# A conditioned convolution and mixing kernel: another order on SyncE's queue, wider waits on TensorE, another walk through ScalarE's output

## The chip, the core and the metric

The kernel runs on one core of a Trainium2 chip. The metric is device time in microseconds (us), the median of several runs. Five engines work side by side: TensorE (PE, with its weight loads shown apart as PEld), VectorE (DVE), ScalarE (ACT), GpSimd (POOL) and SyncE (SP), which here does nothing but issue DMAs. Each engine works through its own instructions in order, and semaphores tie them together.

## What is computed

64 samples of 128 channels by 2048 positions pass two residual layers. The first adds a grouped convolution (4 groups of 32 channels, 9 taps) and a per-channel term; the second adds a product with a 128 by 128 matrix that is mixed for each sample out of 8 matrices.

```python
def layer0(x, c, weight, c_weight, bias):
    out = lax.conv_general_dilated(x, weight, window_strides=(1,), padding=[(4, 4)], feature_group_count=4)
    return out + (c @ c_weight.T)[:, :, None] + bias[None, :, None]

def layer1(x, e, W0, b0, W1, b1, W2, b2, weight, bias_k):
    h = gelu(gelu(e @ W0 + b0) @ W1 + b1)
    att = softmax(h @ W2 + b2)
    agg_w = einsum('bk,koi->boi', att, weight[..., 0])
    return einsum('boi,bih->boh', agg_w, x) + (att @ bias_k)[:, :, None]

x = x + layer0(x, ...)
x = x + layer1(x, ...)
```

## The kernel before

A sample is named `(n, k)`: round `n` of 16, `k` of 4. `after(s, d)` is the sample `d` places on, `buf(s)` is 0 or 1 by turns, and nearly every tile exists twice. `done(s, each, lag)` is the count that a semaphore has reached when the sample `lag` places from `s` is through. `pipeline` calls an engine's `slot(s)` for each sample: the first round written out, rounds 1 to 14 in a loop of four slots, the last written out with two slots more. A slot is the time in which TensorE does one sample's worth of work.

The positions of a sample are dealt into 4 phases of 512 (position 4n+q is element n of phase q), and all numbers are split into a high and a low part. One sample goes through these stations:

- SP, `load` (L224): `x_in`, 1 MB, from HBM. It waits until ACT has read the same buffer two samples ago (`x_split_ph`).
- ACT, `split_phases` (L418): `x_ph` from `x_in`, reading every fourth element.
- DVE, `round_x` and `rest_x` (L480, L486): `x_hi`, `x_lo`.
- PE, `conv_step` (L357): 36 steps for each of four row groups of the array, into four banks of PSUM.
- ACT `round_y` (L428) and DVE `rest_y` (L497): `y_hi` and `y_lo`, one bank each call. A bank is free for the next sample once its `y_lo` is made, and the first conv step of that bank waits for that (L354).
- PE, `mix_step` (L377): 12 steps for each phase `r`, into the other four banks, with the sample's matrix `mix_rep`. These follow the conv steps: row group `t` runs four steps (LAG) behind row group `t-1`, so phase `r` of a sample starts 36+4r steps into the next slot and ends 48+4r steps in. A slot has 48 steps for each row group.
- ACT, `take_z` (L439), twice a sample: two banks at a time into `z_out`, with the bias added. It raises `z_read`.
- SP, `store` (L255): `z_out`, 1 MB, to HBM.

The matrix of a sample comes on another way. POOL (`mix_matrix`, L588 to L611) sums the eight matrices with the sample's weights into `mix_parts`; it starts when the `z_out` of four samples before has been taken, and before L608 it waits until `mix_parts` of two samples before has been stored (`mix_stored`). SP stores it to `mix_dram` (`store_mix`, L235, 128 KB), waits for the landing (`mix_stored`) and then loads it back four times over, once for each row group, into `mix_rep` (`load_mix`, L247, 4 times 128 KB). All four must have landed (`mix_loaded`) before PE's first mix step of that sample.

All these DMAs go through SP's one queue, in the order of its slot:

```python
            def slot(s):
                load_mix(s)
                store_mix(after(s, 1))
                store(after(s, -2))
                load(after(s, AHEAD))
```

with AHEAD = 4. ACT's order in slot `s` is `take_z` of sample s-2 (two calls), `split_phases` of s+2, and four calls of `round_y` of s; DVE's is x of s+1, then four `rest_y` of s.

Of the kernel before, what the change touches and what calls it, by code (L numbers as in the profile page):

```python
# [12 lines left out]
PH = 4  # L13
# [3 lines left out]
AHEAD = 4  # L17
# [3 lines left out]
def after(sample, lag):  # L21
    n, k = sample
    return n + (k + lag) // U, (k + lag) % U
# [7 lines left out]
def done(sample, each=1, lag=0):  # L31

    n, k = sample
    return n * (U * each) + (k + 1 + lag) * each


def buf(sample):
    return sample[1] % 2
# [8 lines left out]
def at_least(eng, sem, value):  # L47
    if isinstance(value, int) and value <= 0:
        return
    eng.wait_ge(sem, value)  # L50


def cond_resid_kernel(nc, x, cond, bias, conv_w, ctx_w, w0, b0, w1, b1, w2, b2, mix_w, mix_b, out):
    NS, C, T = x.shape
# [12 lines left out]
    with ExitStack() as stack:  # L67
# [26 lines left out]
        z_out = two(sb, "z_out", [P, T])  # L94
# [47 lines left out]
        z_ps = ps[:, G:G + PH, :]  # L142
# [50 lines left out]
        def is_sample(s, b):  # L193
            return isinstance(s[0], int) and number(s) == b
# [14 lines left out]
        @block.sync  # L209
        def _(sp):  # L210
            def ahead(*values):

                for v in values:
                    if not isinstance(v, int):
                        sp.compute_val(v)
                return values

            def load(s):
                if not exists(s):
                    return  # L220
                b, taken = ahead(number(s), done(s, lag=-2))

                at_least(sp, x_split_ph, taken)
                sp.dma_start(x_in[buf(s)][:, :], x[b, :, :]).then_inc(x_loaded[buf(s)], DMA)  # L224

            def store_mix(s):

                if not exists(s):
                    return
                b = buf(s)  # L230
                made, taken = ahead(done(s), DMA * G * uses(s))
                sp.wait_ge(mix_made, made)

                at_least(sp, mix_loaded[b], taken)
                sp.dma_start(mix_dram[b][:, :, :], mix_parts[b][:, :, :].bitcast(F32)).then_inc(mix_stored[b], DMA)  # L235

            def load_mix(s):

                if not exists(s):
                    return  # L240
                b = buf(s)
                stored, mixed = ahead(DMA * (uses(s) + 1), done(s, PH, lag=-2))
                sp.wait_ge(mix_stored[b], stored)

                at_least(sp, z_ready, mixed)
                for r in range(PH):
                    sp.dma_start(mix_rep[b][Q * r:Q * r + Q, :, :, :].bitcast(F32).rearrange("c g h o -> c g (h o)"),  # L247
                                 mix_dram[b].rearrange("(g c) h o -> c g (h o)", g=G)).then_inc(mix_loaded[b], DMA)

            def store(s):  # L250
                if not exists(s):
                    return
                b, read = ahead(number(s), done(s, 2))
                sp.wait_ge(z_read, read)
                sp.dma_start(out[b, :, :], z_out[buf(s)][:, :]).then_inc(z_stored[buf(s)], DMA)  # L255

            sp.dma_start(cw_nat[:, :, :], conv_w[:, :, :]).then_inc(conv_w_loaded, DMA)
            load((0, 0))
            for to, of in (
                (cond_nat[:, :], cond[:, :]),  # L260
                (ctxw_nat[:, :], ctx_w[:, :]),
                (w0_sb[:, :], w0[:, :]),
                (cols[:, 0:1], bias.rearrange("(c a) -> c a", a=1)),
                (cols[:, 1:2], b0.rearrange("(c a) -> c a", a=1)),
                (cols[:, 2:3], b1.rearrange("(c a) -> c a", a=1)),
                (mixb_sb[:, :], mix_b[:, :]),
                (w1_sb[:, :], w1[:, :]),
                (w2_sb[:, :], w2[:, :]),
                (b2_sb[:, :], b2.rearrange("(a k) -> a k", a=1)),
                (mixw_nat[:, :, :], mix_w.rearrange("k o i a -> o k (i a)")),  # L270
            ):
                sp.dma_start(to, of).then_inc(weights_loaded, DMA)
            load((0, 1))
            load((0, 2))
            load((0, 3))

            store_mix((0, 0))

            def slot(s):
                load_mix(s)  # L280
                store_mix(after(s, 1))
                store(after(s, -2))
                load(after(s, AHEAD))

            pipeline(sp, slot)
            sp.wait_ge(z_stored[0], DMA * (NS // 2))
            sp.wait_ge(z_stored[1], DMA * (NS // 2))

        @block.tensor
        def _(pe):  # L290
# [71 lines left out]
            def mix_step(s, r, i):  # L362

                if not exists(s):
                    return
                rows = slice(Q * r, Q * r + Q)
                if i == 0:
                    if is_sample(s, NS - 1):
                        pe.wait_ge(y_lo_made, done(s, G))
                    if r == 0:  # L370
                        pe.wait_ge(mix_loaded[buf(s)], DMA * G * (uses(s) + 1))
                    if r % 2 == 0:

                        at_least(pe, z_read, done(s, 2, lag=-2) + r // 2 + 1)
                g, term = i // 3, i % 3
                h, yy = ((0, y_hi), (1, y_hi), (0, y_lo))[term]
                mm = pe.matmul(z_ps[:, r, :], mix_rep[buf(s)][rows, g, h, :], yy[buf(s)][rows, g, :],  # L377
                               start=i == 0, stop=i == MIX - 1)
                if i == MIX - 1:
                    mm.then_inc(z_ready, 1)  # L380
# [29 lines left out]
        @block.scalar  # L410
        def _(act):
            def split_phases(s):
                if not exists(s):
                    return
                act.wait_ge(x_loaded[buf(s)], DMA * (uses(s) + 1))

                at_least(act, x_lo_made, done(s, lag=-2))
                nc.scalar.activation(x_ph[buf(s)][:, :, :], x_in[buf(s)][:, :].rearrange("c (n q) -> c q n", q=PH),  # L418
                                     ACT.Copy).then_inc(x_split_ph, 1)

            def round_y(s, g):
                if not exists(s):
                    return
                act.wait_ge(y_ready, done(s, G, lag=-1) + g + 1)

                if g == 0:
                    at_least(act, z_ready, done(s, PH, lag=-2))
                nc.scalar.activation(y_hi[buf(s)][:, g, :], y_ps[:, g, :], ACT.Copy).then_inc(y_hi_made, 1)  # L428

            def take_z(s, h):  # L430
                if not exists(s):
                    return
                act.wait_ge(z_ready, done(s, PH, lag=-1) + 2 * h + 2)
                if h == 0:
                    act.wait_ge(par_made, done(s))

                    at_least(act, z_stored[buf(s)], DMA * uses(s))
                pair = slice(2 * h, 2 * h + 2)
                nc.scalar.activation(z_out[buf(s)][:, :].rearrange("c (n q) -> c n q", q=PH)[:, :, pair],  # L439
                                     z_ps[:, pair, :].rearrange("c q n -> c n q"),  # L440
                                     ACT.Identity, bias=par[s[1]][:, NK:NK + 1]).then_inc(z_read, 1)

            def copy(o, i):
                return nc.scalar.activation(o, i, ACT.Copy)

            split_phases((0, 0))
            copy_taps(act, (2, 3), copy)
            act.wait_ge(wt_split, 1)
            act.wait_ge(cw_cleared, 1)
            for r in range(PH):  # L450
                copy(cw_hi[:, r:r + K, Q * r:Q * r + Q], wt_hi[:, :, :].bitcast(F32)).then_inc(cw_hi_placed, 1)
            split_phases((0, 1))

            act.wait_ge(weights_loaded, DMA * 11)
            act.wait_ge(mlp_mm, 1)
            nc.scalar.activation(h1[:, :], ps[:, 5, 0:NS], ACT.Gelu, bias=cols[:, 1:2]).then_inc(mlp_act, 1)
            act.wait_ge(mlp_mm, 2)
            nc.scalar.activation(h2[:, :], ps[:, 5, 0:NS], ACT.Gelu, bias=cols[:, 2:3]).then_inc(mlp_act, 1)
            act.wait_ge(soft, 3)
            nc.scalar.activation(expd[:, :], logit[:, :], ACT.Exp, bias=ntop[:, 0:1]).then_inc(mlp_act, 1)  # L460

            def slot(s):
                take_z(after(s, -2), 0)
                take_z(after(s, -2), 1)
                split_phases(after(s, 2))

                for g in range(G):
                    round_y(s, g)

            pipeline(act, slot)  # L470
# [171 lines left out]
```

## Time and profile before

| what | value |
|---|---|
| time, median of 3 runs | 765.69 us (764.83 to 766.96) |
| the profiled execution: its time / its span | 765.69 us / 763.9 us |
| busy: PE, PEld | 739.5 us (97%), 702.7 us (92%) |
| busy: ACT, POOL, DVE | 557.0 us (73%), 440.6 us (58%), 413.8 us (54%) |
| DMA, mean over the span | 232 GB/s |
| granted TensorE clock, tenths of full speed in 40 slices | 8, 7, 8 in the first three, 9 or more in the other 37 |

The span runs from the first to the last instruction; the time of the execution has 1.8 us around it. The profile names for each group of instructions what ended the idle time before it, and for each DMA the time from its issue to its landing. In the timeline a DMA's row stands at its issue on SP's queue (SPq), and the duration there is that of issuing.

### The profile page before, as it was taken

Reading aid. Unit: us, or ns where it says so; the run is one execution under the profiler, and the core shown is the slowest. Engines: PE = TensorE matmul, PEld = TensorE weight load, DVE = VectorE, ACT = ScalarE, POOL = GpSimd, SP = SyncE. Lnnn points to the kernel's source line nnn. Section 1 sums busy time; section 2 is a strip of 40 time slices with the busy share of each in tenths; the row PEclk is TensorE's granted clock in tenths of the full one; section 3 lists DMA queues with packets and bytes.
Section 4 is the critical chain, followed back from the end, with each engine's and each line's share of the span. In section 5 each row is a group of like instructions: output and inputs, shape, how many; then the busy total and the mean of one; then the engine's idle time right before and its main releaser. Section 6 shows DMA issues by size and latency. Waiting matters only on the chain.

```text
span 763.9 us, 29144 instructions
## 1 busy us (share of the span) xinstructions
PE 739.5 (97%) x12347; PEld 702.7 (92%) x12347; DVE 413.8 (54%) x410; ACT 557.0 (73%) x460; POOL 440.6 (58%) x589
## 2 busy tenths in 40 slices
PE   3969999999999999999999999999999999999997
PEld 2749999999999999999999999999999999999996
DVE  4355666456555655654565556456555645654541
ACT  5426787777777777777777787787788777777843
POOL 1079997665565566556556655655665565556510
PEclk8789999999999999999999999999999999999999
DMA  6116987766676676667667766766776676677534
GB/s 222 46 35 188 296 292 264 275 240 233 248 277 238 224 271 239 239 242 281 239 224 265 252 237 235 284 236 226 259 263 234 233 280 239 227 255 266 189 120 179
DMA packets 66824, 177.43 MB, mean 232 GB/s; under 512 B 7850, under 2 KB 50418, under 8 KB 50418
## 3 DMA queue, kind: packets, MB, share of 16 engines
q1 hardware_dynamic: 66802, 177.10, 65.6%
q8 instruction: 18, 0.29, 0.2%
q14 instruction: 4, 0.03, 0.0%
HBM read 101.57 MB, written 75.50 MB: 232 GB/s over the span
## 4 chain that ended last, share of the span: by engine, by line
PE 95%; DMA 1%; POOL 1%; DVE 1%; ACT 1%; issue 0%; SPq 0%
PE ps L357 76%; PE ps L377 18%; DMA x_in<-in_x_dram 1%; POOL mix_prod L598 1%; ACT x_ph L418 0%; DMA mix_rep<-mix_dram 0%; DVE x_lo L486 0%; POOL mix_prod L593 0%; PE ps L333 0%; DMA mix_dram<-mix_parts 0%; PE ps L316 0%; DVE cw_lo L513 0%; SPq L247 0%; ACT z_out L439 0%; DVE x_hi L480 0%
## 5 line engine op out<-in xcount | busy, mean ns | idle before, releaser
L357 PE MATMUL ps<-x_hi,cw_hi 32*128 32x512 f32 x3072 | 648.2, 392 | 10.1 <-DVE x_lo L486 7.4
L357 PE MATMUL ps<-x_lo,cw_hi 32*128 32x512 f32 x3072 | 648.0, 392 | 0.0
L357 PE MATMUL ps<-x_hi,cw_lo 32*128 32x512 f32 x3072 | 647.7, 392 | 0.0
L357 PEld LDWEIGHTS ps<-x_hi,cw_hi 32*128 32x128 f32 x3072 | 498.6, 185 | 17.4 <-issue 10.7
L357 PEld LDWEIGHTS ps<-x_lo,cw_hi 32*128 32x128 f32 x3072 | 499.4, 185 | 6.7 <-issue 0.8
L357 PEld LDWEIGHTS ps<-x_hi,cw_lo 32*128 32x128 f32 x3072 | 500.1, 185 | 5.6 <-issue 0.6
L497 DVE TENSOR_TENSOR y_lo<-ps,y_hi 128x512 fp32r<-128x512 f32 x256 | 177.0, 692 | 312.8 <-ACT y_hi L428 311.8
L377 PE MATMUL ps<-y_hi,mix_rep 32*128 32x512 f32 x2048 | 337.9, 387 | 3.5 <-DMA mix_rep<-mix_dram 3.5
L377 PE MATMUL ps<-y_lo,mix_rep 32*128 32x512 f32 x1024 | 285.8, 386 | 0.0
L377 PEld LDWEIGHTS ps<-y_hi,mix_rep 32*128 32x128 f32 x2048 | 254.7, 184 | 12.8 <-DMA mix_rep<-mix_dram 3.9
L418 ACT ACTIVATE x_ph<-x_in 128x2048 f32<-128x2048 f32 x64 | 250.2, 3910 | 4.6 <-DMA x_in<-in_x_dram 4.6
L428 ACT ACTIVATE y_hi<-ps 128x512 fp32r<-128x512 f32 x256 | 153.4, 599 | 121.4 <-PE ps L357 121.4
L439 ACT ACTIVATE z_out<-ps,par 128x1024 f32<-128x1024 f32 x128 | 153.6, 1200 | 62.9 <-PE ps L377 62.9
L377 PEld LDWEIGHTS ps<-y_lo,mix_rep 32*128 32x128 f32 x1024 | 188.0, 184 | 4.5
L588 POOL COPY par<-table 128x9 f32 (+1 forms) x64 | 41.0, 641 | 257.2 <-ACT z_out L439 217.1
L486 DVE TENSOR_TENSOR x_lo<-x_ph,x_hi 128x2048 fp32r<-128x2048 f32 x64 | 149.5, 2336 | 2.2
L598 POOL TENSOR_TENSOR mix_prod<-mix_prod 128x512 f32<-128x512 f32 (+1 forms) x128 | 136.5, 1066 | 10.0
L593 POOL TENSOR_TENSOR mix_prod<-mixw_t,par 128x512 f32<-128x512 f32 x128 | 132.7, 1058 | 5.2
L480 DVE CAST x_hi<-x_ph 128x2048 fp32r<-128x2048 f32 x64 | 79.9, 1249 | 0.1
L605 POOL TENSOR_TENSOR mix_f<-mix_sum_f,ident 128x128 f32<-128x128 f32 x64 | 32.5, 507 | 5.0
L601 POOL TENSOR_TENSOR mix_sum_f<-mix_prod 128x128 f32<-128x128 f32 x64 | 32.5, 507 | 5.0
L611 POOL TENSOR_TENSOR mix_parts<-mix_f,mix_parts 128x128 fp32r<-128x128 f32 x64 | 31.6, 494 | 5.0
(68 smaller groups left out, 80.6 us busy)
## 6 DMA issues: line engine op xcount, KB each, us to landing
x_in<-in_x_dram SPq DMA_DIRECT2D x64, 1024.0 KB, 4.9
out_dram<-z_out SPq DMA_DIRECT2D x64, 1024.0 KB, 4.2
mix_rep<-mix_dram SPq DMA_DIRECT2D x256, 128.0 KB, 2.5
mix_dram<-mix_parts SPq DMA_DIRECT2D x64, 128.0 KB, 2.2
mixw_nat<-in_L_cond_weight_dram SPq DMA_DIRECT2D x1, 512.0 KB
cw_nat<-in_L_cond_weight_dram SPq DMA_DIRECT2D x1, 144.0 KB, 2.2
w_sb<-in_L_cond_W_dram SPq DMA_DIRECT2D x2, 64.0 KB
ctxw_nat<-in_L_cond_c_weight_dram SPq DMA_DIRECT2D x1, 64.0 KB
```

The lines of the kernel that those rows point to most:

```text
L357: mm = pe.matmul(y_ps[:, g, :], w[rows, m, :], x_at(xx[buf(s)], rows, m), start=i == 0, stop=i == CONV - 1)
L377: mm = pe.matmul(z_ps[:, r, :], mix_rep[buf(s)][rows, g, h, :], yy[buf(s)][rows, g, :], start=i == 0, stop=i == MIX - 1)
L418: nc.scalar.activation(x_ph[buf(s)][:, :, :], x_in[buf(s)][:, :].rearrange("c (n q) -> c q n", q=PH), ACT.Copy).then_inc(x_split_ph, 1)
L428: nc.scalar.activation(y_hi[buf(s)][:, g, :], y_ps[:, g, :], ACT.Copy).then_inc(y_hi_made, 1)
L439: nc.scalar.activation(z_out[buf(s)][:, :].rearrange("c (n q) -> c n q", q=PH)[:, :, pair], z_ps[:, pair, :].rearrange("c q n -> c n q"), ...
L480: nc.vector.tensor_copy(x_inner(x_hi[buf(s)]), x_ph[buf(s)][:, :, :]).then_inc(x_hi_made, 1)
L486: nc.vector.tensor_tensor(x_inner(x_lo[buf(s)]), x_ph[buf(s)][:, :, :], x_inner(x_hi[buf(s)]).bitcast(F32), ALU.subtract).then_inc(x_lo_ma ...
L497: nc.vector.tensor_tensor(y_lo[buf(s)][:, g, :], y_ps[:, g, :], y_hi[buf(s)][:, g, :].bitcast(F32), ALU.subtract).then_inc(y_lo_made, 1)
L588: nc.gpsimd.tensor_copy(par[s[1]][:, :], table[:, number(s), :]).then_inc(par_made, 1)
L593: nc.gpsimd.tensor_tensor(mix_prod[:, ks, :], mixw_t[:, ks, :], par[s[1]][:, ks].unsqueeze(2).broadcast_to([P, NK // 2, P]), ALU.mult).the ...
L598: nc.gpsimd.tensor_tensor(mix_prod[:, 0:half, :], mix_prod[:, 0:half, :], mix_prod[:, half:2 * half, :], ALU.add).then_inc(mix_sum, 1)
L601: nc.gpsimd.tensor_tensor(mix_sum_f[:, :], mix_prod[:, 0, :], mix_prod[:, 1, :], ALU.add).then_inc(mix_sum, 1)
```

## The change

Three edits, and nothing else.

On SP the slot's four actions stand in another order, `store_mix` is that of sample s in place of s+1, and the single `store_mix((0, 0))` ahead of the loop goes. On PE the wait for `y_lo_made` of the whole sample, which only the last sample had, stands before the first mix step of every sample, and the wait for `z_read` stands at all four phases in place of phases 0 and 2, with the same values. On ACT, `take_z` walks through the same two banks bank by bank, in place of two elements (one of each bank) at a time.

```diff
@@ sync
-            store_mix((0, 0))
-
             def slot(s):
+                load(after(s, AHEAD))
+                store_mix(s)
+                store(after(s, -2))
                 load_mix(s)
-                store_mix(after(s, 1))
-                store(after(s, -2))
-                load(after(s, AHEAD))
@@ tensor, mix_step
                 if i == 0:
-                    if is_sample(s, NS - 1):
+                    if r == 0:
                         pe.wait_ge(y_lo_made, done(s, G))
-                    if r == 0:
                         pe.wait_ge(mix_loaded[buf(s)], DMA * G * (uses(s) + 1))
-                    if r % 2 == 0:
-
-                        at_least(pe, z_read, done(s, 2, lag=-2) + r // 2 + 1)
+
+                    at_least(pe, z_read, done(s, 2, lag=-2) + r // 2 + 1)
@@ scalar, take_z
-                nc.scalar.activation(z_out[buf(s)][:, :].rearrange("c (n q) -> c n q", q=PH)[:, :, pair],
-                                     z_ps[:, pair, :].rearrange("c q n -> c n q"),
+                nc.scalar.activation(z_out[buf(s)][:, :].rearrange("c (n q) -> c q n", q=PH)[:, pair, :], z_ps[:, pair, :],
                                      ACT.Identity, bias=par[s[1]][:, NK:NK + 1]).then_inc(z_read, 1)
```

In a compiled slot of SP's loop (a slot of even samples; the names' last digit is the buffer), before:

```order
L247 DMA mix_rep0<-mix_dram0 32x4x256 [waits z_ready,mix_stored0]
L247 DMA mix_rep0<-mix_dram0 32x4x256 x3
L215 ISA
L235 DMA mix_dram1<-mix_parts1 128x256 [waits mix_loaded1,mix_made]
L215 ISA
L255 ISA [waits z_read]
L255 DMA out_dram<-z_out0 128x2048
L215 ISA
L224 ISA [waits x_split_ph]
L224 DMA x_in0<-in_x_dram 128x2048
```

and with the change, the same slot:

```order
L224 ISA [waits x_split_ph]
L224 DMA x_in0<-in_x_dram 128x2048
L215 ISA
L235 DMA mix_dram0<-mix_parts0 128x256 [waits mix_loaded0,mix_made]
L215 ISA
L255 ISA [waits z_read]
L255 DMA out_dram<-z_out0 128x2048
L215 ISA
L247 DMA mix_rep0<-mix_dram0 32x4x256 [waits z_ready,mix_stored0]
L247 DMA mix_rep0<-mix_dram0 32x4x256 x3
```

The load of x has moved from the slot's end to its head, and the load of `mix_rep0` now waits for the store of `mix_dram0` that stands in the same slot, with both 1 MB transfers ahead of it in the queue.

On PE, where the first mix step of a sample stands in the loop, before:

```order
L357 MATMUL ps<-x_lo0,cw_hi 128x512
L371 ISA
L50 ISA [waits mix_loaded1]
L377 MATMUL ps<-y_hi1,mix_rep1 128x512 [waits z_read]
L357 MATMUL ps<-x_lo0,cw_hi 128x512
```

and with the change:

```order
L355 MATMUL ps<-x_lo0,cw_hi 128x512
L367 ISA
L368 ISA [waits y_lo_made]
L50 REGISTER_ALU [waits mix_loaded1]
L373 MATMUL ps<-y_hi1,mix_rep1 128x512 [waits z_read]
L355 MATMUL ps<-x_lo0,cw_hi 128x512
```

One waiting instruction more stands ahead of the first mix matmul; the added waits of phases 1 and 3 ride on their matmuls.

## Rows read from the trace of the kernel before

**Rows 1.** Busy time by engine in one slot of the middle.

```profile
core 0: us, PE busy (x) PEld busy (x) DVE busy (x) ACT busy (x) POOL busy (x), PEclk, DMA share, GB/s
387.60:398.70 11.10, 11.10 (x197) 10.67 (x193) 6.17 (x7) 8.58 (x8) 6.58 (x9) 1.00 0.71 248
```

**Rows 2.** Waits: who waited for whom, total us, times, longest.

```profile
PE ps L377 <- DMA mix_rep<-mix_dram: 3.5, 1, 3.5
```

**Rows 3.** Timeline of ACT: start, duration, what, idle before.

```profile
385.27 1.20 ACT L439 ACTIVATE z_out<-ps,par 128x1024 f32<-128x1024 f32 x1 [0.29 <-PE ps L377]
387.15 1.20 ACT L439 ACTIVATE z_out<-ps,par 128x1024 f32<-128x1024 f32 x1 [0.68 <-PE ps L377]
388.23 3.91 ACT L418 ACTIVATE x_ph<-x_in 128x2048 f32<-128x2048 f32 x1
392.72 0.60 ACT L428 ACTIVATE y_hi<-ps 128x512 fp32r<-128x512 f32 x1 [0.58 <-PE ps L357]
```

**Rows 4.** Timeline of SP's queue in the same slot: issues.

```profile
387.20 1.74 SPq L247 DMA_DIRECT2D mix_rep<-mix_dram  x4
...
392.30 0.34 SPq L224 DMA_DIRECT2D x_in<-in_x_dram  x1
```

**Rows 5.** Timeline of weight loads: the next slot's first mix step.

```profile
403.40 0.18 PEld L377 LDWEIGHTS ps<-y_hi,mix_rep 32*128 32x128 f32 x1
```

**Rows 6.** Forms of instructions: count, busy us, mean ns of one.

```profile
L418 ACT ACTIVATE x_ph<-x_in 128x2048 f32<-128x2048 f32 x64 | 250.2, 3910 | 4.6 <-DMA x_in<-in_x_dram 4.6
L439 ACT ACTIVATE z_out<-ps,par 128x1024 f32<-128x1024 f32 x128 | 153.6, 1200 | 62.9 <-PE ps L377 62.9
L552 DVE TENSOR_TENSOR aggb_prod<-aggb_prod,table 128x512 f32<-128x512 f32 x1 | 0.7, 693 | 0.0
L508 DVE TENSOR_TENSOR wt_lo<-wt_f,wt_hi 128x288 fp32r<-128x288 f32 x1 | 0.5, 459 | 0.0
L456 ACT ACTIVATE h<-ps,cols 128x64 f32<-128x64 f32 x1 | 0.3, 314 | 0.0
L557 DVE TENSOR_TENSOR table<-agg_b,ctx_c 128x64 f32<-128x64 f32 x1 | 0.3, 275 | 0.0
```

**Rows 7.** The page's DMA issues: count, KB each, median us from issue to landing.

```profile
x_in<-in_x_dram SPq DMA_DIRECT2D x64, 1024.0 KB, 4.9
out_dram<-z_out SPq DMA_DIRECT2D x64, 1024.0 KB, 4.2
mix_rep<-mix_dram SPq DMA_DIRECT2D x256, 128.0 KB, 2.5
mix_dram<-mix_parts SPq DMA_DIRECT2D x64, 128.0 KB, 2.2
```

**Rows 8.** Timeline of SP's queue in the first slots: issues with others ahead.

```profile
58.70 1.11 SPq L224 DMA_DIRECT2D x_in<-in_x_dram  x1
60.66 1.74 SPq L247 DMA_DIRECT2D mix_rep<-mix_dram  x4
...
84.64 0.44 SPq L255 DMA_DIRECT2D out_dram<-z_out  x1
...
87.65 2.00 SPq L247 DMA_DIRECT2D mix_rep<-mix_dram  x4
...
94.52 0.38 SPq L255 DMA_DIRECT2D out_dram<-z_out  x1
...
98.33 1.75 SPq L247 DMA_DIRECT2D mix_rep<-mix_dram  x4
```

**Rows 9.** Landing of the x issued at 58.70 (us after issue).

```profile
x_in<-in_x_dram SPq DMA_DIRECT2D x1, 1024.0 KB, 6.0
```

**Rows 10.** Landing of the fourth mix_rep issued by 62.40, 89.65 and 100.08.

```profile
mix_rep<-mix_dram SPq DMA_DIRECT2D x1, 128.0 KB, 4.7
...
mix_rep<-mix_dram SPq DMA_DIRECT2D x1, 128.0 KB, 7.2
...
mix_rep<-mix_dram SPq DMA_DIRECT2D x1, 128.0 KB, 5.5
```

**Rows 11.** Timeline of POOL in the same slot as rows 3.

```profile
394.57 0.47 POOL L608 TENSOR_TENSOR mix_parts<-mix_sum_f,ident 128x128 fp32r<-128x128 f32 x1
```

## The prediction

> **What bounds the kernel now.** I read the waits first, then one slot of the middle, engine by engine. TensorE is busy for the whole of a slot: 11.10 of 11.10 us at full clock [rows 1], and of all its waits only one is for the matrix of a sample, 3.5 us, once, at the first sample [rows 2]. So a slot is 11.1 us long because TensorE has 48 steps in it for each row group, 0.231 us a step, and nothing else matters while it arrives in time. ACT works 8.58 us of a slot, POOL 6.58, DVE 6.17, and the DMA engines 71% [rows 1]. The change touches no matmul. What has to be asked is which arrival it brings close to its deadline.
>
> Three times carry the argument, all of one slot. ACT takes z of sample s-2 in two calls, at 385.27 and 387.15, and the phases of sample s+2 from 388.23 for 3.91 us [rows 3]. That end releases the load of x at 392.30, the last action of SP's slot; the `mix_rep` loads of sample s went out at its head, at 387.20 [rows 4]. TensorE first needs that matrix at 403.40 [rows 5]. Before, the fourth load is issued by 388.94 and lands in about 2.5 us [rows 4, 7], at 391.4: 12 us early.
>
> **SP's new order.** In the new slot the x load stands first. It waits for `x_split_ph`, so everything behind it waits for ACT's end too: the store of the matrix, the store of z, and the four `mix_rep` loads, which also wait until the matrix store of the same slot has landed. The chain is now x issue, x transfer, matrix store, landing, loads, landing, and it must fit between x issue and 403.40. That budget was not used by anything before: 403.40 - 392.30 = **11.1 us** with ACT as it is.
>
> What it costs depends on whether transfers on this queue go past each other. They don't, by the rows of the start: an x load issued at 58.70 lands after 6.0 us, at 64.7 [rows 8, 9]; the `mix_rep` loads issued from 60.66, two us behind it, would land by 64.5 (fourth issue at 61.97, plus 2.5) if they went past, and the fourth lands after 4.7, at 66.7 [rows 8, 10], 2.0 us after x. I take it that each transfer is served behind those ahead of it.
>
> Lower end of the chain: x lands after 4.9 [rows 7], the matrix store behind it about 0.3 later (out takes 4.2 and the small store 2.2 us for 896 KB more or less, so 128 KB cost 0.29 and 1 MB 2.3 [rows 7]), that is 5.2; four loads on an empty queue take 1.3 to the fourth issue and 2.5 to its landing, 3.8 together [rows 4, 7]: 9.0 us. With z's 1 MB ahead of the loads: 4.9 + 0.3 + 2.3 + 2.0 = 9.5. Whole groups of one out, one x and four `mix_rep` loads, queued together in the start, took longer: from 94.52 to the landing of the fourth load at 99.65 + 5.5 = 105.1 it is 10.6 us (four issues take the row's 1.75, so the fourth starts three quarters in), from 84.64 to 89.15 + 7.2 = 96.35 it is 11.7 [rows 8, 10]. If transfers did go past each other it would be 0.5 to the store's issue, 2.2, and 3.8: 6.5. The new slot puts the same transfers in one queue, reads beside writes, so the groups are the nearest rows, the less loaded one above all. I take **10.6**, with 6.5 and 11.7 as ends. With ACT unchanged this would just fit into 11.1.
>
> The z store goes out about 1 us after x, at 393.3 in place of 389.7, and is due two slots later; nothing. On POOL, L608 of the sample two on comes at 394.57 [rows 11] and waits for the matrix store to land, which is now 392.3 + 5.2 = 397.5. That is 3 us of waiting for the two last operations of POOL's 6.58 us; they end by 399, and the next sample's start, which is released by the next `take_z`, is at 399.6. What POOL makes there is due a slot later. The cover is just enough, and a miss of some us would still be hidden. At the start the first x load of the loop is no longer held behind POOL; since TensorE waits there for the matrix, nothing comes of that.
>
> **ACT's new walk.** Each `take_z` writes 1024 elements, until now in pairs of neighbours, from now on every fourth element alone. The reading becomes contiguous. Now it takes 1200 ns [rows 6]. The same engine reading every fourth element of `x_in` takes 3910 ns for 2048 [rows 6], 1.8 to 1.9 ns each. Is a strided write as dear as a strided read? ACT has no row of one. DVE has: L557 writes one column of nine, 64 elements in 275 ns; its contiguous sisters take 693 for 512 and 459 for 288 [rows 6], so 1.04 ns an element and 0.16 fixed, which makes 226 for 64. The strided write costs (275 - 160)/64 = 1.8 ns an element. I take 1.83 for ACT too, and about 0.25 for the fixed part of a call (314 ns for 64 elements in L456 [rows 6]): 0.25 + 1.87 = **2.12 us** a call. The ends are 1.2, no price at all, and 2.2, from 1.91 ns an element.
>
> The page "ScalarE: Activation LUTs" of the Trainium skill, section "What ACT_TABLE_LOAD costs", has an ACTIVATE with a pointer as bias at 280 ns plus 0.833 ns an element whatever it does, which is an estimate of 1133 ns for a call here. The row of `x_ph` speaks against it, since the same rule gives 1892 ns without a pointer where 3910 were measured. "SBUF — State Buffer", section "Door 1: The DMA port swizzle (why `[64,N]` ≈ `[32,N]`)", states that full rate needs two hits in each 16-byte line, which the pairs have and the new walk has not.
>
> On ACT: the first call ends at 387.39, the second runs to 389.4 to 389.5 in place of 388.35 (calls overlap by 0.12 [rows 3]), and in slots where the two start closer together it is 1.2 late. So `split_phases` and the x issue are 1.1 us late, and the **budget is 10.0 us**. The conv result of bank 0, at 392.72 [rows 3], then waits some 0.6 for ACT, and its `y_lo` is done about 394.7; TensorE wants the bank at 392.6 + 12 steps = 395.3. That still fits, up to a `take_z` of 2.4 us. ACT's slot grows to 8.58 + 1.84 = 10.4 us of 11.1.
>
> **The sum.** Chain 10.6 against budget 10.0 leaves 0.6 us by which the matrix is late. The delay runs in a circle over two slots: mix steps of s, z, ACT, x issue, queue, mix steps of s+2. Two slots therefore take 22.2 + 0.6, and one 11.4. Loads of x exist for 60 slots, and the matrices of samples 3 to 59 hang on this: 57 x 0.3 = 17.1. At the end the last `take_z` is about 1.1 later and the last store with it. The profiled execution took 765.7 with a span of 763.9, the same as the median: 765.7 + 17.1 + 1.1 = **784 us**.
>
> **TensorE's waits.** `y_lo` of sample s is complete 24 steps before, as the conv step of bank 3 already waited for it, and phases 1 and 3 wait for values that phases 0 and 2 have had. None can block. As instructions they cost nothing while the queue holds matmuls ahead; if the engine were bound by its dispatch, 384 instructions in 11.1 us [rows 1] make 29 ns each, and three more in 61 slots 5.3 us.
>
> **Rivals.**
> 1. *The chain fits after all.* Calls of 2.12 us, but the matrix lands within 10.0, as 9.5 from single transfers would have it. Then nothing stalls and only the tail is left: 765.7 + 1.1 = 767, not slower than can be told. It decides at a landing 10.0 us behind the x issue. For it: the group at 94.52 still had a neighbour ahead of it. Against: two whole groups are above 10.
> 2. *The strided write is free.* Calls of 1.2 us, budget 11.1, chain 10.6: no stall, 765.7. (The page on ScalarE named above would have it so.) For it: no ACT row of a strided write. Against: read and write cost 1.8 on DVE. Should the chain be 11.7 then, 0.3 a slot again.
> 3. *The waits cost dispatch*: 765.7 + 5.3 = 771, on top of whichever.
> 4. *Faster by over 0.3%*: it would need the 3.5 us of rows 2 to go, which hang on POOL's first matrix, not on SP.
>
> **Chances.** Forecast 0.57. Rival 1: 0.23. Rival 2: 0.15, of which 0.03 slower by the long chain. Rival 3 alone: 0.02. Rival 4: 0.03. Slower by over 0.3% (2.3 us, about what a measurement of this kernel can tell from no change): 0.57 + 0.03 + 0.02 = 0.62. Same: 0.23 + 0.12 = 0.35. Faster: 0.03. The range goes from rival 2, 765, to a chain of 11.35, which makes (11.35 - 10.0)/2 x 57 + 1.1 = 40 us: 805. Beyond it lies some 0.07 for the long group, and 0.03 for faster.
>
> **What would show it.** `take_z` at 2.1 us or at 1.2. In SP's timeline x first, `mix_rep` some 5.3 us behind it; landings of `mix_rep` well over 2.5. In TensorE's waits a new line `ps` on `mix_rep` with some 57 times and 0.3 us each; the slot at 11.4 in place of 11.1. A line of `y_lo` or `z_read` there instead would make the step on ACT's lateness wrong; landings of 2.5 behind a running z store would make the queue wrong.

## The result, and the profile after

The changed kernel takes **811.58 us** (median of 4 runs, 810.05 to 813.57), the kernel before, beside it on the same chip, 765.97 us (4 runs). The ratio is 1.060, with a 95% interval of 1.057 to 1.0625: 46 us slower where 18 were forecast, and 7 us above the upper end of the range. The profiled execution took 808.3 us with a span of 806.5.

From the page of the changed kernel, busy time, chain, the groups and the DMA issues (columns as in [rows 6, 7]):

```profile
PE 755.8 (94%) x12347; PEld 669.2 (83%) x12347; DVE 411.4 (51%) x410; ACT 644.6 (80%) x460; POOL 448.7 (56%) x589
...
DMA 33%; PE 28%; ACT 21%; issue 9%; SPq 6%; DVE 1%; POOL 1%; ACTq 1%
...
L435 ACT ACTIVATE z_out<-ps,par 128x1024 f32<-128x1024 f32 x128 | 257.1, 2117 | 24.8 <-PE ps L373 24.8
...
L603 POOL TENSOR_TENSOR mix_parts<-mix_sum_f,ident 128x128 fp32r<-128x128 f32 x64 | 72.9, 1139 | 228.5 <-DMA mix_dram<-mix_parts 228.5
...
x_in<-in_x_dram SPq DMA_DIRECT2D x64, 1024.0 KB, 6.4
out_dram<-z_out SPq DMA_DIRECT2D x64, 1024.0 KB, 8.1
mix_rep<-mix_dram SPq DMA_DIRECT2D x256, 128.0 KB, 3.0
mix_dram<-mix_parts SPq DMA_DIRECT2D x64, 128.0 KB, 6.2
```

`take_z` went from 1200 ns [rows 6] to 2117. The same bytes land later: x after 6.4 us in place of 4.9, z after 8.1 in place of 4.2, the small matrix store behind x after 6.2 [rows 7]. The chain that ended last, TensorE's before, now runs for most of the time through DMAs and ACT.

Waits of TensorE, of its weight loads and of POOL (total us, times, longest):

```profile
PE ps L373 <- DMA mix_rep<-mix_dram: 24.3, 33, 3.0
...
PEld ps L373 <- issue: 48.3, 54, 3.4
...
POOL mix_parts L603 <- DMA mix_dram<-mix_parts: 228.5, 56, 4.8
```

Before, TensorE waited once for a matrix [rows 2]. Now its matmuls do 33 times, and the weight loads of the mix steps stand still 54 times. The two lines show one and the same kind of standstill, at the matmul and at the weight load ahead of it, so they are not to be added.

Timeline of SP's queue over two slots of the middle (start, duration of the issue, what):

```profile
402.64 0.36 SPq L224 DMA_DIRECT2D x_in<-in_x_dram  x1
403.18 0.34 SPq L235 DMA_DIRECT2D mix_dram<-mix_parts  x1
403.80 0.34 SPq L255 DMA_DIRECT2D out_dram<-z_out  x1
409.29 1.74 SPq L247 DMA_DIRECT2D mix_rep<-mix_dram  x4
413.69 0.36 SPq L224 DMA_DIRECT2D x_in<-in_x_dram  x1
...
420.46 1.74 SPq L247 DMA_DIRECT2D mix_rep<-mix_dram  x4
425.99 0.36 SPq L224 DMA_DIRECT2D x_in<-in_x_dram  x1
```

and the chain of waits in the same stretch:

```profile
398.60 3.88 ACT x_ph L414
402.64 0.36 SPq L224
403.18 6.09 DMA mix_dram<-mix_parts
...
410.61 3.29 DMA mix_rep<-mix_dram
414.01 0.49 PE ps L373
```

This is one turn of the circle. `split_phases` ends, x goes out at 402.64, the matrix store behind it lands at 409.27, the fourth load goes out at 410.61 and lands at 413.90, and TensorE's mix steps start at 414.01. From there to the x issue that closes the turn, at 425.99, it is 11.98 us. The turn takes 23.35 us in place of 22.2. TensorE is busy for 22.61 of a stretch of that length, taken 1.2 us later:

```profile
403.80:427.15 23.35, 22.61 (x388) 20.34 (x384) 12.41 (x12) 19.90 (x14) 14.11 (x19) 1.00 0.74 237
```

(columns: stretch; its length, then busy time and instructions of PE, PEld, DVE, ACT and POOL; granted clock, DMA share, GB/s). The clock is full; what is lost is waiting.

**Where the 42.6 us of span lie.** In every kernel SP issues x once a slot, so the x issues are a ruler. The last one and the one 44 before it stand, in the kernel before and then in the changed one, at

```profile
214.56 0.34 SPq L224 DMA_DIRECT2D x_in<-in_x_dram  x1
...
703.40 0.34 SPq L224 DMA_DIRECT2D x_in<-in_x_dram  x1
```

```profile
226.28 0.36 SPq L224 DMA_DIRECT2D x_in<-in_x_dram  x1
...
742.85 0.36 SPq L224 DMA_DIRECT2D x_in<-in_x_dram  x1
```

The 44 slots between them grew from 488.8 to 516.6 us, by 27.7 or **0.63 a slot**; what lies ahead of them grew by 11.7, of which 16 slots at 0.63 make 10; and what follows, from 60.5 to 63.6, by 3.1. Between the medians it is 45.6, as the profiled execution of the changed kernel is 3 us under its median. The next section uses the same ruler.

### The profile page after: what moved, and what is told of

It reads as the page before. It is cut to its first block, busy times and chain, and to the rows that moved or that the text cites. A ratio compares the mean times of both kernels' runs of the same rounds, so it can differ in the third digit from the quotient of the medians.

```text
span 806.5 us, 29186 instructions
## 1 busy us (share of the span) xinstructions
PE 755.8 (94%) x12347; PEld 669.2 (83%) x12347; DVE 411.4 (51%) x410; ACT 644.6 (80%) x460; POOL 448.7 (56%) x589
## 4 chain that ended last, share of the span: by engine, by line
DMA 33%; PE 28%; ACT 21%; issue 9%; SPq 6%; DVE 1%; POOL 1%; ACTq 1%
DMA mix_dram<-mix_parts 21%; PE ps L373 14%; ACT x_ph L414 14%; PE ps L355 13%; DMA mix_rep<-mix_dram 11%; ACT z_out L435 7%; SPq L247 4%; SPq L224 1%; DMA x_in<-in_x_dram 1%; POOL mix_prod L593 1%; DVE x_lo L481 0%; POOL mix_prod L588 0%; PE ps L331 0%; ACTq L50 0%; ACTq L67 0%
## 5 line engine op out<-in xcount | busy, mean ns | idle before, releaser
L355 PE MATMUL ps<-x_hi,cw_hi 32*128 32x512 f32 x3072 | 668.7, 395 | 10.3 <-DVE x_lo L481 7.7
L355 PE MATMUL ps<-x_lo,cw_hi 32*128 32x512 f32 x3072 | 668.7, 395 | 0.0
L355 PE MATMUL ps<-x_hi,cw_lo 32*128 32x512 f32 x3072 | 667.8, 395 | 0.0
L355 PEld LDWEIGHTS ps<-x_hi,cw_hi 32*128 32x128 f32 x3072 | 476.8, 185 | 26.7 <-issue 10.9
L355 PEld LDWEIGHTS ps<-x_lo,cw_hi 32*128 32x128 f32 x3072 | 478.2, 185 | 17.4 <-issue 1.2
L355 PEld LDWEIGHTS ps<-x_hi,cw_lo 32*128 32x128 f32 x3072 | 477.6, 185 | 13.9 <-issue 0.6
L373 PE MATMUL ps<-y_hi,mix_rep 32*128 32x512 f32 x2048 | 348.3, 391 | 28.4 <-DMA mix_rep<-mix_dram 24.3
L435 ACT ACTIVATE z_out<-ps,par 128x1024 f32<-128x1024 f32 x128 | 257.1, 2117 | 24.8 <-PE ps L373 24.8
L603 POOL TENSOR_TENSOR mix_parts<-mix_sum_f,ident 128x128 fp32r<-128x128 f32 x64 | 72.9, 1139 | 228.5 <-DMA mix_dram<-mix_parts 228.5
L583 POOL COPY par<-table 128x9 f32 (+1 forms) x64 | 14.3, 224 | 61.4 <-DVE table L552 38.8
```

The costliest lines, as they stand in the source:

```text
L355: mm = pe.matmul(y_ps[:, g, :], w[rows, m, :], x_at(xx[buf(s)], rows, m), start=i == 0, stop=i == CONV - 1)
L603: nc.gpsimd.tensor_tensor(mix_parts[buf(s)][:, 0, :], mix_sum_f[:, :], ident[:, :], ALU.add).then_inc(mix_hi_made, 1)
```

## The experiments

All runs are of the one core, each beside the kernel before on the same chip (765.2 to 766.0 us in the batches). "Loop" is the mean of the last 44 slots, "ahead" the time of the x issue in front of them, "after it" what follows the last x issue.

| kernel | time, us | ratio (95%) | loop | ahead | after it |
|---|---|---|---|---|---|
| before | 765.97 | | 11.11 | 214.6 | 60.5 |
| the change | 811.58 | 1.060 (1.057 to 1.0625) | 11.74 | 226.3 | 63.6 |
| SP's order alone | 785.95 | 1.026 (1.023 to 1.028) | 11.42 | 220.8 | 61.8 |
| ACT's walk alone | 770.62 | 1.006 (1.004 to 1.009) | 11.11 | 215.5 | 65.0 |
| PE's waits alone | 766.74 | 1.001 (1.000 to 1.002) | 11.11 | 214.1 | 60.4 |
| change without PE's waits | 813.94 | 1.062 (1.060 to 1.064) | 11.85 | 227.4 | 66.8 |
| z store last | 770.25 | 1.007 (1.005 to 1.009) | 11.11 | 216.8 | 61.8 |
| x load last | 771.58 | 1.007 (1.005 to 1.009) | 11.11 | 216.3 | 65.0 |
| matrix store ahead of x | 808.53 | 1.056 (1.052 to 1.060) | 11.68 | 225.4 | 66.8 |
| matrix stored a slot ahead | 772.94 | 1.010 (1.008 to 1.012) | 11.11 | 218.8 | 63.0 |
| z store first | 772.63 | 1.010 (1.007 to 1.013) | 11.11 | 216.4 | 63.7 |
| z store on ACT's queue | 790.58 | 1.033 (1.031 to 1.035) | 11.16 | 227.0 | 69.4 |
| change with one more ACT call | 829.30 | 1.084 (1.081 to 1.086) | 12.11 | 231.2 | 63.3 |
| ACT's walk, last two samples in pairs | 765.69 | 0.999 (0.998 to 1.000) | 11.11 | 214.1 | 59.8 |

None is faster than the kernel before.

### The three parts, each by itself

SP's order alone: the kernel before with the hunk of the diff under `sync`.

> Only SP's new order; ACT's walk and TensorE's waits as before. Theory (a circle over two slots: z on ACT, x issue, queue, matrix, mix steps): the chain from x issue to the last mix_rep landing is as in the changed kernel, 11.3 to 11.5 us, the budget is back at 11.1, so 0.2 to 0.4 us is missing in two slots, 0.1 to 0.2 in one: 772 to 778 us, take_z at 1.2 us. Rival (the order of the queue costs the same whatever ACT does, as the DMA engines are slower in it): a loss of 30 to 45, near 800. Rival (the order alone fits): 766.

It took 785.95 us, above the 772 to 778 expected, and its loop 11.42. The chain was longer than its budget even without ACT's part, which the prediction held for just short enough. Its chain of waits:

```profile
403.33 0.36 SPq L224
403.87 6.66 DMA mix_dram<-mix_parts
...
411.86 3.37 DMA mix_rep<-mix_dram
415.35 0.49 PE ps L375
...
426.41 0.36 SPq L224
```

From x issue to the fourth landing it is 11.90 us; the turn takes 23.08. In the mean of the loop, at 22.84 a turn, the chain is 0.2 us shorter.

ACT's walk alone: the kernel before with the hunk under `scalar`.

> Only take_z walks bank by bank. Both theories: take_z at 2.12 us, slot of 11.1 us as before, since mix_rep is loaded at the head of SP's slot and lands 12 us early; 767 us, the tail alone longer by about 1.1. Rival (ACT's lateness reaches TensorE by y_lo and the bank, or POOL, by the start of the next matrix): a slot over 11.1 and 770 or more.

It took 770.62 us where 767 was expected. The loop is untouched at 11.11; the loss stands behind the last x issue, 65.0 in place of 60.5 us. Windows of 2 us there, first of this kernel, then of the kernel before at the same place of the program (columns as above):

```profile
751.30:753.30 2.00, 2.00 (x23) 1.66 (x18) 0.96 (x2) 1.71 (x2) 0.00 (x0) 1.00 0.00 0
753.30:755.30 2.00, 1.55 (x8) 0.94 (x7) 0.00 (x0) 2.00 (x2) 0.00 (x0) 0.84 0.00 0
755.30:757.30 2.00, 2.00 (x16) 1.58 (x13) 0.00 (x0) 0.64 (x1) 0.00 (x0) 0.50 0.31 131
757.30:759.30 2.00, 2.00 (x21) 1.81 (x21) 0.00 (x0) 0.00 (x0) 0.00 (x0) 0.50 0.93 393
```

```profile
751.90:753.90 2.00, 2.00 (x17) 1.66 (x14) 0.45 (x1) 1.36 (x2) 0.00 (x0) 1.00 0.00 0
753.90:755.90 2.00, 2.00 (x26) 1.73 (x26) 0.00 (x0) 0.99 (x1) 0.00 (x0) 1.00 0.13 57
```

The last sample has no conv steps of a next one beside its mix steps. Two calls of 2.1 us in a row keep the banks from TensorE, which does 8 matmuls in two microseconds (1.55 busy); then the granted clock falls from 1.00 to 0.50, that is from 2.4 to 1.2 GHz, and the last steps run at half speed. Before, the same steps ran at 1.00.

The clock does not fall behind this pause in every run. Here is the same place of "z store last" (below), which has the same walk and the same loop time:

```profile
753.66:755.66 2.00, 1.60 (x11) 1.02 (x7) 0.18 (x1) 2.00 (x2) 0.00 (x0) 1.00 0.00 0
755.66:757.66 2.00, 2.00 (x16) 1.67 (x19) 0.00 (x0) 1.66 (x1) 0.00 (x0) 1.00 0.00 0
```

The pause is there (1.60 busy), the clock stays at 1.00, and 61.8 us follow the last x issue. So of the 4.5 us at the end some 1.3 belong to the longer calls and the pause, and some 3.2 to the clock. The profiled execution of the full change kept its clock too (1.62 busy, then 1.00), and the one of the change without PE's waits did not (1.62 busy, then 0.65 and 0.50; 66.8 us after the last x issue, against 63.6). What decides it no run here shows.

PE's waits alone (hunk under `tensor`), and the change without them.

> Only the added waits on TensorE. Theory: every value waited for was reached long before, no cost: 766 us within 1. Rival (each waiting instruction costs dispatch, 29 ns and three in a slot): 771.

> The changed kernel with TensorE's waits as before. Theory: the same as the changed kernel, 810 to 813 us. Rival (the waits carry part of the loss): clearly lower, 806 or less.

766.74 and 813.94 us. The waits cost nothing that can be told.

### What makes the chain long

The z store behind the loads, in the changed kernel:

```diff
                 store_mix(s)
-                store(after(s, -2))
                 load_mix(s)
+                store(after(s, -2))
```

> The changed kernel, but in SP's slot the store of z stands behind the four mix_rep loads (load, store_mix, load_mix, store). Theory (the long chain is the queue's service in order, and z's 1 MB ahead of the loads is part of it): x, matrix store and the four loads alone, 5 to 6.5 us to the store's landing and 3.8 behind it, 9 to 10.3 against a budget of 10.0; stalls of 0.15 a slot at most, 770 to 780 us. What x's landing shows beside: about 5 us if in the changed kernel (6.4) it was slowed by the z store that is written at the same time, still 6.4 if a transfer that meets an idle queue is slow by itself. Rival (the place of x at the head is what costs, z's store passes beside it): 805 or more.

770.25 us, with no standstill in the loop. From the page:

```profile
x_in<-in_x_dram SPq DMA_DIRECT2D x64, 1024.0 KB, 5.1
out_dram<-z_out SPq DMA_DIRECT2D x64, 1024.0 KB, 4.3
mix_rep<-mix_dram SPq DMA_DIRECT2D x256, 128.0 KB, 2.5
mix_dram<-mix_parts SPq DMA_DIRECT2D x64, 128.0 KB, 4.9
```

Taking z's store out from between the matrix store and the loads did two things: the loads no longer queue behind it, and **x, which stands ahead of it in the queue, lands 1.3 us sooner** (5.1 in place of 6.4), and the matrix store with it.

The z store first, so that it is nearly through when x goes out:

```diff
             def slot(s):
+                store(after(s, -2))
                 load(after(s, AHEAD))
                 store_mix(s)
-                store(after(s, -2))
                 load_mix(s)
```

> The changed kernel, but z's store stands ahead of the x load (store, load, store_mix, load_mix): it needs only take_z, not the split, and goes out some 3.9 us ahead of x. Theory: it is over before x starts, so x lands after 5, the matrix store at 5.6, the loads at 9.4 against a budget of 10.0: no stall, 770 to 771. Rival (the matrix round trip behind x alone is too long): 780 or more.

772.63 us; x lands after 5.2, the matrix store after 4.9, `mix_rep` after 2.6, and z, issued at 402.02, 3.4 us ahead of x, after 4.3. The loop is 11.11. So x is stretched by a 1 MB write that runs beside it for its whole length, as it does when issued 1.2 us behind. Whether a write issued just ahead of x would do the same is not shown: in none of these loops does one stand so close ahead of it, and in the loop of the kernel before, with z issued 2.6 us ahead, x lands after 4.9 [rows 7].

The x load last, in its old place, with the rest of the new order:

```diff
             def slot(s):
-                load(after(s, AHEAD))
                 store_mix(s)
                 store(after(s, -2))
                 load_mix(s)
+                load(after(s, AHEAD))
```

> The changed kernel, but the x load stands last again (store_mix, store, load_mix, load), while the matrix is still stored in the slot in which it is loaded. Theory: the matrix store no longer hangs on ACT's split and goes out as soon as POOL has made it, the loads follow z's store early in the slot, no stall: 770 to 771 us, as with ACT's new walk alone. Rival (the store and the load of the matrix in one slot is what costs, wherever x stands): over 790.

771.58 us, loop 11.11: the new place of the matrix store beside its loads does no harm without x ahead of them.

The matrix stored a slot ahead, as before the change, with x at the head:

```diff
                 load(after(s, AHEAD))
-                store_mix(s)
-                store(after(s, -2))
                 load_mix(s)
+                store_mix(after(s, 1))
+                store(after(s, -2))
```

> The changed kernel, x still at the head of SP's slot, but the matrix loaded in a slot is the one stored in the slot before (load, load_mix(s), store_mix(s+1), store). Theory: the loads go right behind x, landing 5 to 6.5 plus 2 us after its issue, 7 to 8.5 against 10.0; no stall, 770 to 771. Rival (x at the head alone costs): over 790.

772.94 us, loop 11.11. Its loads land after 5.4 us, behind x, but need no landing of a store first, and go out at once:

```profile
407.87 0.34 SPq L224 DMA_DIRECT2D x_in<-in_x_dram  x1
408.43 1.94 SPq L247 DMA_DIRECT2D mix_rep<-mix_dram  x4
```

So they have landed some 7.6 us after x's issue, within the budget.

The matrix store ahead of x, so that its landing is early and the loads follow both 1 MB transfers without a wait:

```diff
             def slot(s):
-                load(after(s, AHEAD))
                 store_mix(s)
+                load(after(s, AHEAD))
                 store(after(s, -2))
                 load_mix(s)
```

> The changed kernel, but the matrix store stands ahead of the x load (store_mix, load, store, load_mix). It lands while SP waits for ACT, so the four loads are issued some 1.2 us behind x instead of 6.7. Theory of service in order: they still go behind x and z, landing 10.3 to 11 us behind the x issue against a budget of 10.0; 780 to 800 us, mix_rep landings of 7 to 9 us. Rival (only the round trip of the matrix store costs; loads pass the large transfers): mix_rep lands about 3 us after its issue, no stall, 770 to 771.

808.53 us, as slow as the change, and slower than either theory said. From its page and its SP timeline:

```profile
mix_rep<-mix_dram SPq DMA_DIRECT2D x256, 128.0 KB, 8.2
```

```profile
400.05 0.36 SPq L224 DMA_DIRECT2D x_in<-in_x_dram  x1
400.69 0.34 SPq L255 DMA_DIRECT2D out_dram<-z_out  x1
401.24 2.59 SPq L247 DMA_DIRECT2D mix_rep<-mix_dram  x4
...
412.19 0.36 SPq L224 DMA_DIRECT2D x_in<-in_x_dram  x1
```

128 KB issued within a microsecond or two of 2 MB take 8.2 us to land, as long as z takes (8.4), where they take 2.5 alone [rows 7]. The loads do not go past the large transfers ahead of them. The Trainium skill has this in "DMA: Bandwidth & Descriptors", section "Queues, rings and completion order": on each DMA engine the descriptors of a ring are consumed in order, though a later one may finish its write before an earlier one. The trace agrees, with those 8.2 us. So the chain here (x, z, loads), 11.3 us from the x issue at 400.05 to the fourth landing, is about as long as the change's (x, landing, loads), though it has no wait in it.

In the first slots the order of landing is not that of the queue. In the kernel before, the x issued at 95.17 and the first of the four loads issued from 98.33 take

```profile
x_in<-in_x_dram SPq DMA_DIRECT2D x1, 1024.0 KB, 9.1
...
mix_rep<-mix_dram SPq DMA_DIRECT2D x1, 128.0 KB, 4.4
```

so the load lands at 102.7, 1.6 us ahead of the x in front of it.

The z store taken off SP's queue and issued by ACT on its own, behind `split_phases`:

```diff
                 store_mix(s)
-                store(after(s, -2))
                 load_mix(s)
@@ scalar, slot
                 split_phases(after(s, 2))
+                store(after(s, -2))
```

> The changed kernel, but the store of z is issued by ACT behind its split_phases, at the same time as the x load but on ACT's own DMA queue; SP's slot is load, store_mix, load_mix. Theory (two parts of z's store cost: its write slows the read of x beside it, and in one queue it stands ahead of the four loads): the second goes, the first stays and grows, since the two large transfers now share the engines from the start. x lands after 6.5 to 8, the chain is 11 to 12 us, no gain worth naming: 800 to 820. Rival (only the place ahead of the loads costs): x lands after 5, the loads in 2.5 to 3, 770 to 775.

790.58 us, and not for the reason expected. ACT's sequencer issued the store while the call ahead of it still ran:

```profile
402.70 3.86 ACT L406 ACTIVATE x_ph<-x_in 128x2048 f32<-128x2048 f32 x1
403.10 0.34 ACTq L437 DMA_DIRECT2D out_dram<-z_out  x1
```

3.6 us ahead of x. So it was through early, x landed after 5.1 and the loop kept 11.16. The 23 us lie ahead of the loop (12.4) and behind it (8.9), where rounds are written out. In the last one TensorE was busy for 12.29 of 15 us:

```profile
725.00:740.00 15.00, 12.29 (x185) 11.14 (x184) 5.54 (x7) 9.25 (x8) 6.81 (x11) 0.89 0.47 155
```

There the third and the fourth load of a matrix were issued at 725.40 and 725.88, just behind ACT's z store at 725.16, and the fourth landed after 5.2 us, at 731.1. TensorE's mix steps started at 731.2, after a stretch of 4 us (728 to 732) in which it was busy for 1.28, and over the next 4 us the mean granted clock was 0.57. Up to the x issue at 226.99 its matmuls wait five times for a matrix, 9.8 us in all, where the kernel before waits once, 3.5 [rows 2]. Why the matrices come late there is not shown. As a test of two queues against one this run is inconclusive.

### The circle

The changed kernel with one more ACT call of 512 elements a slot, into a tile that nobody reads, ahead of `split_phases`:

```diff
                 take_z(after(s, -2), 1)
+                at_least(act, spare_made, done(s, lag=-1))
+                nc.scalar.activation(spare[:, :], cw_hi[:, 0:4, :].bitcast(F32).rearrange("p m c -> p (m c)"),
+                                     ACT.Copy).then_inc(spare_made, 1)
                 split_phases(after(s, 2))
```

> The changed kernel with one more copy of 512 elements on ACT in every slot ahead of split_phases, about 0.6 us alone and 0.5 behind another call. Theory of the circle over two slots: the x issue is later by d = 0.5 to 0.65, so each slot by d/2, 0.25 to 0.33; times 59 slots 15 to 19 us: 826 to 831. Rival (a circle of one slot, every slot pays all of it): 841 to 850. Rival (the DMA engines bound the slot): no change, 812.

829.30 us, 17.7 more than the change. The call measures

```profile
L463 ACT ACTIVATE spare<-cw_hi 128x512 f32<-128x512 f32 x66 | 43.2, 654 | 0.0
```

654 ns, of which 0.11 overlaps the next, so 0.54 on the path; over two slots that is 0.27 a slot, and 61 of them 16.5. Between the medians it is 17.7, or 0.29 a slot; between the two profiled executions the ruler has 0.37, of which at most 0.05 comes from the changed kernel's lying 3 us under its median. In the changed kernel ACT was idle for 3.4 us of the turn (23.35 - 19.90). A call for which it had room costs between half (0.29 of 0.54) and two thirds (0.37) of its length in every slot, and not nothing or all of it. By the medians that is what a circle over two slots would do; what makes the loop of the profiled execution longer than that is not shown.

### The end

ACT's walk alone, but with the last two samples walked in pairs as before (the lines that come on top of the new walk; `o` and `z` are its output and input):

```diff
+                if isinstance(s[0], int) and number(s) >= NS - 2:
+                    o, z = o.rearrange("c q n -> c n q"), z.rearrange("c q n -> c n q")
```

> The kernel before with ScalarE's new walk over z (take_z in out-channel order, 2.1 us instead of 1.17 us) for every slot but the last two samples, which keep the old walk in pairs; SyncE's order stays that of before. Theory: all that the new walk cost when it stood alone (p2_act_only, 770.6 us against 765.8 us) arises behind the last samples, where two slow take_z in a row hold TensorE's last mix steps back and the granted clock then falls to half; with those two samples in the old walk the time is that of before, 766 us (765 to 767.5). Rival: the loss is spread over the loop or lies at the start, where the new walk is still in place; then 770 to 771 us, as p2_act_only.

765.69 us, the time of before, although 124 of 128 calls take 2.1 us. All that the walk costs by itself arises behind the last samples.

## Why the prediction was off

**Right.** `take_z` was put at 2.12 us, from ACT's strided read and one strided write of DVE [rows 6], and measures 2117 ns. An estimate by the Trainium skill's rule in "ScalarE: Activation LUTs", section "What ACT_TABLE_LOAD costs", is 1133; the measurement decides against it for this walk. The budget was put at 10.0: by the turn above it is 22.2 - 11.98 = 10.2 to the first mix step and 10.1 to the landing. The circle over two slots, by which an excess counts half in a slot, is borne out by the added call, by the medians. The queue serves in order in the loop, by the store put ahead of x; at the start, where I had read it, small loads do land before an x ahead of them, so those rows did not show it as they were taken to. PE's waits are free, and POOL's 228.5 us of waiting are hidden. Rivals 2, 3 and 4 fall, and so does rival 1: there was a standstill in the loop.

**Wrong: the length of the chain.** "I take **10.6**, with 6.5 and 11.7 as ends" is the step. It measures 11.26 in the turn shown, and 10.1 + 1.26 = 11.4 in the mean of the loop (44 slots at 0.63). An excess over the budget is what remains of two numbers near each other: 0.6 was forecast and it is 1.26, so 0.3 became 0.63 a slot, and 17.1 us became some 38, for the 60 slots with x. By the parts of the sum that gave 9.5: "x lands after 4.9, the matrix store behind it about 0.3 later", 5.2 in all, measures 6.6 (409.27 - 402.64), and this is 1.4 of the 1.8 that are missing; "2.3 + 2.0" for z and the loads measures 4.6. The sign given for it, `mix_rep` some 5.3 us behind x, is off in the same way: it goes out 6.65 behind. The 4.9 came from a queue in which x was the last to be issued, 2.6 us behind z. In the new slot z's write stands right behind it, and with the write moved away x is back at 5.1. The 10.6 itself was no sum but a whole group of the start. I had chosen it for its "reads beside writes", but it is counted from the issue of z, which stands ahead of x there; from its x at 95.17 it is 10.0, and its loads wait for no store that lies behind x. So the group held neither the new order nor the landing in the middle. The ends held the value; the choice within them did not. With 20 us for each 0.7 of chain the range was cut at 11.35, which leaves 38.5 for the loop and 1.1 for the rest: the loop alone, some 38, still lies in it; start and end carried the profiled execution out, and the median lies 3 us further.

**Wrong: "With ACT unchanged this would just fit into 11.1."** SP's order alone stands at a chain of 11.7 in the mean against its budget of 11.0, and costs 20 of the change's 46 us. ACT's walk, which by itself costs 5 at the end and nothing in the loop, adds the other 26 on top of it, since the circle then counts its longer calls: the turn less the chain is 11.2 us with SP's order alone (23.08 - 11.90) and 12.1 with the change (23.35 - 11.26). The chain is 0.3 longer there than in the change, and x lands after 6.6 in place of 6.4. ACT's walk is not what shortens it: in the change without PE's waits, which has that walk and ran beside SP's order alone on the same chip, x also lands after 6.6. What those two share against the change is the chip and TensorE's waits as they were before; which of them the 0.3 comes from is not shown.

**Wrong: the end.** "The last `take_z` is about 1.1 later": the walk alone puts 4.5 us behind the last x issue. The step counted calls of ACT, and where the clock held ("z store last") that is nearly all there is, 1.3 us with the pause in which TensorE, with no conv steps left to do, waits for the banks. In the walk alone the granted clock fell to 0.50 behind that pause, and this had no place in the step. In the full change the end grew by 3.1 with the clock at 1.00; part of it is one more standstill for a matrix, 1.1 us at 753.97, behind the last x issue.

**Small: the start.** I had nothing there. The four other orders on SP's queue whose loop stays at 11.11 start 1.7 to 4.2 us later ("ahead" in the table), and the change's own 11.7 leave as much beside the 10 of the circle. In the one that starts 4.2 later (the matrix stored a slot ahead) TensorE's one wait for a matrix is 5.7 us in place of 3.5 [rows 2]; the rest is not taken apart.

## What to carry to other kernels

Where a transfer is moved behind others in a queue, write down the whole chain to its consumer with landings as they will be in the new neighbourhood: a read that has a write of its size beside it is not the read that the page shows now. If the chain closes on itself (ACT releases the load, the load delays the matmuls, the matmuls release ACT), an engine on it that is idle for part of the turn has no slack, and each tenth of a microsecond over the budget counts in every turn; then the range must follow the uncertainty of the excess, not of the chain. And look at the last tiles apart: what is hidden by a neighbour's work in the loop stands open there.

## What the hardware showed that I had not expected

- A 1 MB read at the head of the queue landed after 6.4 us with a 1 MB write issued 1.2 us behind it, after 5.1 with that write moved behind the loads, and after 5.2 with the write issued 3.4 us ahead. The write took 8.1, 4.3 and 4.3 us.
- An ACTIVATE that writes every fourth f32 element of SBUF from a contiguous PSUM read took 2117 ns for 1024 elements, one that writes pairs 1200 ns.
- A DMA that ACT issues does not wait for the ACTIVATE ahead of it to end: it stood 0.4 us behind that call's start, 3.5 us before its end.
- In ACT's walk alone a stretch of two microseconds in which TensorE was busy for 1.55 was followed by a granted clock of 0.50, and it was still 0.50 in the second window after, although TensorE was busy all through both. The same pause at the same place left the clock at 1.00 in two other runs (1.60 busy with the z store last, 1.62 in the changed kernel).
- At the start of the kernel before, a 128 KB load landed 1.6 us ahead of a 1 MB load issued 3.2 us ahead of it on the same queue; in the middle of the loop the DMAs of that queue landed in the order of their issue.
